# Skewing the low modes loop by one image, and near sampling's coefficients one burst ahead

**Profile.** How to read it: one execution, slowest core, us unless ns; L and a number is a source line. 1 busy time by engine, 2 the same in 40 slices (tenths; PEclk the granted TensorE clock), 3 DMA queues, 4 the chain that set the end, 5 groups by cost and what they waited for, 6 DMA issues and landing times. The chain is left out here.

```text
span 11483.3 us, 107785 instructions
## 1 busy us (share of the span) xinstructions
PE 8070.7 (70%) x36435; PEld 4368.1 (38%) x36436; DVE 6592.0 (57%) x9234; ACT 2144.9 (19%) x3096; POOL 4738.7 (41%) x2911
## 2 busy tenths in 40 slices
PE   5777773878767757757793857758497886087877
PEld 4555563555533323322231222212122221065656
DVE  3666300222238878877794857768487887433333
ACT  2333200333231001000111111111111111033332
POOL 0000004777611111117795866758387876012112
PEclk8777655878878878889896978879698997598999
DMA  4333453343332232221101101010201010923222
GB/s 78 59 59 59 68 70 55 94 117 99 92 82 55 57 64 53 57 60 28 30 1 29 25 23 31 15 39 1 53 1 31 1 30 18 193 62 85 62 76 72
DMA packets 760602, 626.42 MB, mean 55 GB/s; under 512 B 267028, under 2 KB 647103, under 8 KB 758706
## 3 DMA queue, kind: packets, MB, share of 16 engines
q1 hardware_dynamic: 683676, 566.09, 23.0%
q0 software_dynamic: 37408, 43.07, 1.5%
q10 hardware_dynamic: 39024, 10.62, 0.7%
HBM read 458.44 MB, written 161.12 MB: 54 GB/s over the span
## 5 line engine op out<-in xcount | busy, mean ns | idle before, releaser
L1598 POOL TENSOR_TENSOR df_work<-df_work 128x1024 f32<-128x1024 f32 (+1 forms) x1280 | 3065.5, 2395 | 791.2 <-DVE df_work L1657 560.2
L1657 DVE TENSOR_TENSOR df_work<-df_pmix,df_x 128x1024 f32<-128x1024 f32 (+1 forms) x1664 | 1888.8, 1172 | 352.0 <-PE df_pmix L1523 349.7
L1523 PE MATMUL df_pmix<-df_work,df_mix 32*128 32x512 f32 x6400 | 1376.5, 680 | 290.4 <-DVE df_work L1625 205.5
L1497 PE MATMUL df_pa<-df_x,df_field_taps 128*114 128x512 f32 x2304 | 1177.2, 632 | 189.2 <-PEq L43 92.5
L607 POOL DMA_INDIRECT fu_gathered<-embedding_table,fu_idx x1024 | 985.4, 962 | 400.5 <-issue 333.3
L1523 PEld LDWEIGHTS df_pmix<-df_work,df_mix 32*128 32x128 f32 x6400 | 393.8, 192 | 1218.2 <-DVE df_work L1657 762.7
L1154 POOL TENSOR_TENSOR sm_prod<-sm_prod,sm_raws 128x512 f32<-128x512 f32 x128 | 222.6, 1739 | 1525.9 <-DVE sm_prod L1146 1525.9
L1511 PE MATMUL df_pspread<-df_fields,df_spread 115*128 115x512 f32 x1536 | 770.0, 640 | 0.0
L2287 POOL TENSOR_TENSOR ci_tiles<-ci_tiles,ci_nb 128x512 f32<-128x512 f32 x128 | 133.6, 1044 | 1512.8 <-DMA ci_tiles<-map_x 1512.8
L1497 PEld LDWEIGHTS df_pa<-df_x,df_field_taps 128*114 128x114 f32 x2304 | 371.6, 181 | 938.7 <-issue 911.3
L1088 PE MATMUL sm_conv<-sm_x,sm_w 128*128 128x512 f32 x1280 | 601.0, 616 | 135.5 <-DVE sm_prod L1146 109.2
(11 more groups left out here) (461 smaller groups left out, 13011.5 us busy)
## 6 DMA issues: line engine op xcount, KB each, us to landing
ci_tiles<-map_x SPq DMA_DIRECT2D x512, 128.0 KB, 2.6
df_x<-map_x SPq DMA_DIRECT2D x18, 2112.0 KB, 21.5
fm_x<-arg_x SPq DMA_DIRECT2D x18, 2080.0 KB, 21.3
fm_xh<-arg_x SPq DMA_DIRECT2D x72, 512.0 KB, 11.4
in_x<-map_x SPq DMA_DIRECT2D x18, 2048.0 KB, 21.7
sm_x<-map_x SPq DMA_DIRECT2D x16, 2080.0 KB, 20.9
fu_x<-arg_x SPq DMA_DIRECT2D x16, 2048.0 KB, 18.7
fu_work<-arg_x SPq DMA_DIRECT2D x256, 128.0 KB
```

The source lines that it names most:

```text
L1497: last = nc.tensor.matmul(t.pa[0:FIELDS, :], t.field_taps[:, tap, :], x[:, 1 + 4 * k + ky:5 + 4 * k + ky, 1 + kx:1 + kx + W], start=(tap = ...
L1523: last = nc.tensor.matmul(t.pmix[:, (STEPS * k + j) % 2, i, :], t.mix[part][row:row + STRIP, e, :], t.coefs[row:row + STRIP, part, :], sta ...
L1598: nc.gpsimd.tensor_tensor(acc, acc, product(k, j), ALU.add).then_inc(s["pool_added"], 1)
L1657: nc.vector.tensor_tensor(out, src, shifted(k, row, col, distance, len(which)), ALU.mult).then_inc(s["mix_read"], 1)
```

**Starting point.**

- time, median of 3 runs: 11493.13 us (11484.59 to 11507.61)
- profiled execution, its own time: 11485.05 us
- its span: 11483.3 us
- PE busy: 8070.7 us (70%)
- DVE busy: 6592.0 us (57%)
- POOL busy: 4738.7 us (41%)
- ACT busy: 2144.9 us (19%)
- mean granted TensorE clock: 0.817 of full speed

**Task.**

```python
q = (xp * 100.0).astype(jnp.int32)          # xp: x with a border of 1, 'edge'
hv = sum of the 9 shifts of q in a 3x3 box
idx = (jnp.abs(hv) % NPAT_S).astype(jnp.float32).mean(axis=1).astype(jnp.int32)
lo = jnp.fft.rfft2(x, norm='ortho')[:, :, :32, :17]
mag = jnp.abs(lo).mean(axis=(1, 2, 3))
```

**Change tried.** The modes loop becomes one function, `one_block`, called once ahead of the loop for the transforms and the norm of image 0, and then eight times. A block quantises and box-sums image b, normalised with the statistics that the block before left, while TensorE transforms image b+1, whose rows were loaded a block earlier. Statistics of image b+1 stand between the box sums; its norm is finished near the block's end. ScalarE copies the modes out of PSUM unscaled, and they are scaled when they are stored. The last block of the loop transforms image 0 once more. In near sampling the coefficients of the second part are made after burst 1 in place of bursts 2 and 3, those of the next strip's first part after burst 5 in place of bursts 5 and 6; the end of the strip's sum, the reduction of the offsets' maxima, the orders of the matmuls and of ScalarE's copies move with them.

The diff, cut to its core (the vector block of the modes loop with its new lines only):

```diff
+        def pieces(x):
             flat = x[:].rearrange("p r w -> p (r w)")
-            piece = [flat[:, PIECE * n:PIECE * n + PIECE] for n in range(NP)]
+            return [flat[:, PIECE * n:PIECE * n + PIECE] for n in range(NP)]
+
+        def one_block(x, b, next_x, next_b, after_b):
+
+            piece = None if b is None else pieces(x)
             with nc.Block() as block:
                 @block.sync
                 def _(sp):
-                    next_b = (pair_of + image + 1) % B
-                    load_with_halo(nc, sp, images[1 - image], a["x"][next_b], loaded, 1)
+                    load_with_halo(nc, sp, next_x, a["x"][next_b], loaded, 1)
                     for quarter in range(4):
                         sp.wait_ge(h_done, 4 * quarter + 4)
-                        load_rows(sp, next_b, quarter)
-                    sp.wait_ge(loaded, 160)
+                        load_rows(sp, after_b, quarter)
+                    sp.wait_ge(loaded, 32)
+                    sp.wait_ge(rows_loaded, 128)
 
                 @block.tensor
                 def _(pe):
...
                             last = nc.tensor.matmul(first[:, g % 4, 96 * j:96 * j + 96], xh[:, 4 * g + j, :], basis_h[:], start=True, stop=True)
                         last.then_inc(h_done, 1)
-                        if g == 3:
-                            gn_tensor(nc, pe, st, stats_s, pair)
-                    pe.wait_ge(h_copied, C // 4)
-                    for g in range(MX // 8):
+                    pe.wait_ge(h_copied, NG)
+                    for g in range(STEPS):
                         if g >= 2:
-                            pe.wait_ge(lo_done, g - 1)
+                            pe.wait_ge(lo_copied, g - 1)
...
-                    for k in range(NCH):
-                        sum_rows(k)
-                        if k >= 2:
-                            sum_channels(k - 2)
-                    sum_channels(NCH - 2)
-                    sum_channels(NCH - 1)
+                    if b is not None:
+                        for k in range(NCH):
+                            sum_rows(k)
+                            if k >= 2:
+                                sum_channels(k - 2)
+                    gn_tensor(nc, pe, st, stats_s, pair)
+                    if b is not None:
+                        sum_channels(NCH - 2)
+                        sum_channels(NCH - 1)
 
                 @block.scalar
...
+                    def copy_w(g):
+                        act.wait_ge(w_done, g + 1)
+                        nc.scalar.copy(lo[:, :, 136 * g:136 * g + 136].rearrange("p v (x y) -> p v x y", y=MY),
+                                       second[:, g % 2, 0:272].rearrange("p (x v y) -> p v x y", v=2, y=MY)).then_inc(lo_copied, 1)
 
...
-                    for g in range(C // 4):
+                    for g in range(NG):
                         copy_h(g)
-                        if g == 7:
-                            gn_scalar(nc, act, st, stats_s)
-                        if g >= 9 and g % 2 == 1:
-                            fields((g - 9) // 2)
-                    for n in range(4, NP):
-                        fields(n)
+                        if b is not None:
+                            field(g // 3, g % 3)
+                    if b is not None:
+                        for n in range(NG, 3 * NP):
+                            field(n // 3, n % 3)
+                            if n in (21, 24, 27):
+                                copy_w((n - 21) // 3)
+                        copy_w(STEPS - 1)
+                        for k in range(NCH):
+                            turn_count(k)
+                    else:
+                        for g in range(STEPS):
+                            copy_w(g)
+                    gn_scalar(nc, act, st, stats_s)
                     act.wait_ge(chain, 2)
-                    nc.scalar.activation(sq[:, 0, :], lo[0:C, 0, :], ACT.Square).then_inc(sq_done, 1)
-                    nc.scalar.activation(sq[:, 1, :], lo[0:C, 1, :], ACT.Square).then_inc(sq_done, 1)
-                    turn_count(0)
+                    nc.scalar.activation(sq[:, 0, :], lo[0:C, 0, :], ACT.Square, scale=rstd[0:C, 0:1]).then_inc(sq_done, 1)
+                    nc.scalar.activation(sq[:, 1, :], lo[0:C, 1, :], ACT.Square, scale=rstd[0:C, 0:1]).then_inc(sq_done, 1)
                     act.wait_ge(chain, 3)
                     nc.scalar.activation(sq[:, 0, :], sq[:, 0, :], ACT.Sqrt, accum_out=st["mag"][0:C, :]).then_inc(mag_done, 1)
-                    for k in range(1, NCH):
-                        turn_count(k)
...
+
+                    def statistics(k):
+                        if k == 0:
+                            dve.wait_ge(loaded, 32)
+                        last = nc.vector.bn_stats(st["raw"][:, k, :], next_x[:, 1 + 4 * k:5 + 4 * k, 1:129])
+                        if k == 15:
+                            last.then_inc(stats_s["own"], 1)
+                    if b is not None:
+                        copy_edges()
+                        for n in range(NP):
+                            nc.vector.tensor_scalar(piece[n], piece[n], mean[:, 0:1], rstd[:, 0:1], ALU.subtract, ALU.mult).then_inc(normed, 1)
+                        for n in range(NP):
+                            truncate(n)
+                        dve.wait_ge(fields_used, NP)
+                        sum_box(0)
+                        sum_box(1)
+                        for k in range(2, NCH):
+                            sum_box(k)
+                            for n in range(3 * (k - 2), min(3 * (k - 2) + 3, 16)):
+                                statistics(n)
+                            wrap(k - 2)
+                    else:
+                        for n in range(16):
+                            statistics(n)
+                    dve.wait_ge(stats_s["own"], 1)
+                    gn_finish(nc, dve, st, stats_s)
+                    nc.vector.tensor_copy(gn[:, bass.ds(next_b, 1), 0], mean[:, 0:1])
+                    nc.vector.tensor_copy(gn[:, bass.ds(next_b, 1), 1], rstd[:, 0:1])
+                    if b is not None:
+                        wrap(NCH - 2)
+                    dve.wait_ge(lo_copied, STEPS)
+                    link(dve, chain, 1, nc.vector.tensor_scalar(st["tmp"][:, 2:3], mean[:, 0:1], -128.0, None, ALU.mult))
                     nc.vector.tensor_tensor(lo[0:C, 0, 0:1], lo[0:C, 0, 0:1], st["tmp"][0:C, 2:3], ALU.add)
                     link(dve, chain, 2, nc.vector.tensor_tensor(lo[C:P, 1, 0:1], lo[C:P, 1, 0:1], st["tmp"][C:P, 2:3], ALU.add))
+                    if b is not None:
+                        wrap(NCH - 1)
                     for v in range(2):
+                        nc.vector.tensor_scalar(modes[:, v, bass.ds(next_b, 1), :].rearrange("p b m -> p (b m)"), lo[:, v, :], rstd[:, 0:1], None, ALU.mult)
                     dve.wait_ge(sq_done, 2)
                     link(dve, chain, 3, nc.vector.tensor_tensor(sq[:, 0, :], sq[:, 0, :], sq[:, 1, :], ALU.add))
+                    if b is not None:
+                        dve.wait_ge(idx_sum, NCH)
+                        nc.vector.tensor_scalar(idxf[:], idxp[:, 0:P], 1.0 / C, -0.5 + 1.0 / 256, ALU.mult, ALU.add).then_inc(edges, 1)
+                        dve.wait_ge(edges, 3)
+                        nc.vector.tensor_scalar(indices[:, bass.ds(b, 1), :].rearrange("p b (h r) -> p (b r) h", h=2), idxf[:].rearrange("p (r h) -> p r h", h=2),
+                                                MAGIC, MAGIC, ALU.add, ALU.subtract)
                     dve.wait_ge(mag_done, 1)
...
+        with nc.Block() as block:
+            @block.sync
+            def _(sp):
+                sp.dma_start(basis_h[:], a["basis_h"]).then_inc(consts, 16)
+                for quarter in range(4):
+                    load_rows(sp, 0, quarter)
+                for dst, src in ((basis_w, "basis_w"), (pair, "pair"), (halves, "halves"), (ident, "ident")):
+                    sp.dma_start(dst[:], a[src]).then_inc(consts, 16)
+                sp.wait_ge(consts, 80)
+                sp.wait_ge(rows_loaded, 128)
+
+            @block.vector
+            def _(dve):
+                nc.vector.memset(magic[:, 0:1], MAGIC)
+                nc.vector.memset(magic[:, 1:2], 0.5 / NPAT_S - 0.5)
+        clear(nc, [rows_loaded])
+        one_block(None, None, images[0], 0, 1)
+        with nc.Fori(0, B, 2) as pair_of:
+            for image in range(2):
+                b = (pair_of + image) % B
+                one_block(images[image], b, images[1 - image], (pair_of + image + 1) % B, (pair_of + image + 2) % B)
         clear(nc, [consts])
 
 
@@ -1532,9 +1555,9 @@
                     gn_tensor(nc, pe, t.st_in, g, t.pair)
                     pe.wait_ge(g["own"], 6)
                 burst(k, 0)
+                spread(k, 1)
+                burst(k, 1)
                 fields(k + 1, (7, 8))
-                burst(k, 1)
-                spread(k, 1)
                 burst(k, 2)
```

(92 more changed lines are left out.)

**Forecast.** TensorE was taken to pace a modes-loop block from its box sums on, GpSimd most near-sampling strips. About 40 us from the modes stage and 40 us from near sampling, 80 off 11493, gave 11413 us, within 11330 to 11490.

**After the run.** New time over old: 0.9839, so faster.

The change took the time from 11491.33 us to 11310.55 us (medians of four runs each), a ratio of 0.9839 with a 95% interval of 0.9822 to 0.9857. The gain is 181 us, where 80 were forecast.

A forecast was written before the change was run, and what follows sets the result against it.

The forecast's parts named there:

- what bounds the block: Modes loop: TensorE paces the work from the box sums on; the next image's statistics, 9.60 us of VectorE, cost little there.
- a block's gain, 12 us forecast: Modes loop: box sums start 18 to 19 us earlier, block's end about 6 us longer; 12 us saved per image, 96 in eight.
- 16 row groups: Row transform in a modes-loop block: about 1.5 us per group, from 6.15 us for four, ahead of the 28.02 us column transform.
- a stretch ahead of the box sums: Start of a modes-loop block: transforms take about 57 us, box sums start from about 60 us, 18 to 19 us earlier.
- The late start of 3 us: Start of a modes-loop block: the row groups of the transform begin 3 us in.
- The block's longer end: End of a modes-loop block: the norm's chain and the mode scaling now stand there, about 6 us more.
- the extra block, 55 us net forecast: Ahead of the modes loop, without quantising or box sums: about 65 us, less some 10 us of loading no longer awaited.
- near sampling, 40 us forecast: Layer 2: GpSimd is the limit in most strips; 5 us per image recovered where VectorE fell behind, 40 us in all.
- the sum of the modes stage, 40 us forecast: Modes stage: 96 us saved over eight images, less the block added ahead of the loop, gives about 40 us.

**Why the direction was right and the size was not.**

**The main cause.** The change gained 181 us. Most of it, 128 us, is the modes loop: a block fell from 143.19 to 123.43 us, because quantising no longer waits for its own image's statistics and norm. In the third block of the loop VectorE began it 22.0 us into the block before, and begins it with the block now; from there to the box sums it took 56.6 and takes 55.0 us, so that the box sums begin 55.0 us into the block in place of 78.6. It is this that pays, and not the skew of the transforms: with the transforms put back beside their own image and only statistics and norm left one block ahead, a block took 123.41 us, and the stage ended 14.2 us earlier still, since the extra block ahead of the loop then has no transform. The modes loop changed alone took 11354.43 us (0.9891 of before), near sampling changed alone 11442.59 us (0.9967). In profiled spans these two save 128.7 and 44.9 us, together 173.6, and the whole change saves 172.5: the parts add up.

**Right: what bounds the block.** The forecast was that TensorE would pace both parts of a block and that the next image's statistics would cost little among the box sums. In the third block after the change the transforms run from 3.2 to 53.3 us into the block, and the box sums start 1.7 us later. That last wait is for VectorE, but VectorE's last pieces had come through ScalarE, which stood 3.88 us for a step of the column transform; and where TensorE starts with the block and not 3.1 to 3.2 us late, the box sums start as much earlier, 51.4 to 51.9 us in. The channel sums of successive chunks come 6.94 us apart, as before, though VectorE has the statistics between them.

**Mis-sized: a block's gain, 12 us forecast and 19.8 measured.** The forecast let TensorE start 3 us into the block, put the 16 row groups of the transform at 1.5 us each and the column transform at 28.02 us, called this 57 us (its own terms give 55.6) and let the box sums follow 3 us behind, at 60: a stretch ahead of the box sums that is 18 to 19 us shorter. It fell by 24.9 us, averaged over seven blocks. The row groups had been priced from four slow ones at the start of the old block; they took 22 us in all up to the column transform, since only the first ones came 1.7 us apart and most others 1.2. The late start of 3 us, read in the third block, is there in three of the eight blocks only, and the box sums followed 1.7 us behind. The block's longer end, forecast at 6 us, was right: 5.4. Over eight blocks the error is 62 us.

**Mis-sized: the extra block, 55 us net forecast and 30.6 measured.** The first block of the loop starts at 198.75 us in place of 168.17. The extra block takes 56.0 us (142.74 to 198.73), but it begins 25.4 us earlier than the old first block, since it needs the rows alone; the image loads while it runs. 10 us had been put down for that.

**Right in size by luck in part: near sampling, 40 us forecast.** The forecast was that GpSimd, busy all the time in most strips, would get back 5 us per image where it waits for VectorE, at the norm and in the last strip. Its additions took 45.8 us less over eight images, and 50.7 less with near sampling changed alone. That GpSimd is the limit in most strips holds: it needs 25.73 us per strip, against 25.82. But its wait at the norm did not shrink, 5.3 us on average in place of 4.8, and 34.3 of the 45.8 us come from the last three images, where GpSimd had waited for VectorE by 1.6 to 2.6 us at every half strip for a stretch ahead of the norm; the forecast had looked at the first image, which has no such waits. With the old order an image took 421.4 to 437.4 us in the three kernels that have it, and the late ones are not the same images in each; with the new order every image of three kernels took 419.0 to 421.3. Why some images fell behind is not shown.

**Not foreseen: code that moved.** Mode mixing, whose text is the same, got 31.2 us shorter. Its loop had been loaded again on each of its four turns, 34 instruction loads, and three of the eight blocks had their first products some 10 us late. After the change there were 7 loads, all in the first turn, and no late block. The kernel before with 64 waits added ahead of that loop, and nothing else, also had 7 loads and was 30.5 us shorter there (546.6 to 516.1): the place of the loop in the instruction stream is the cause. The Trainium skill, in "Runtime: NRT & Kernel Launch", "Instruction fetch mechanics", has TensorE's instructions in a 128 KiB memory refilled in 16 KiB blocks, and a taken branch to a target outside the current two pages stalling for a load. The trace agrees in that 34 loads moved 0.56 MB, about 16 KB each; where the section says that prefetch is purely sequential and no cache benefits from locality, the runs differ, since four turns of the loop took 7 loads where it lay well.

Most of this was lost again in layer 2, where the gaps between images, from GpSimd's last addition of one to its first of the next, grew by 26.9 us in all. Three of the seven grew, by 8.7 to 10.3 us each; they are those where the loop over pairs of images turns, and the other four stayed within 1.7. They grew as much with the modes loop changed alone (1051.1 us against 1023.2) and hardly with near sampling changed alone (1026.1), so they belong to the modes loop's new code and not to the new order. In the gap that was looked at, with the modes loop changed alone, TensorE's first matmuls stopped for 6.00 us for nothing that the profile names, and a 16 KB instruction load fell into that stop. That these gaps too are code loads fits this, but was not isolated.

**The step that failed** is thus the sum of the modes stage, 40 us forecast and 128 measured: the stretch ahead of a block's box sums was put 6 us too long, by too slow a row transform, a late start that most blocks do not have and too long a wait behind the transforms, and the extra block 24 us too dear. The stage accounts for 88 of the some 92 us by which the profiled gain, 172.5 us, passes the 80. The 31 us that mixing gained and the 27 that the gaps lost, both of them with code that only moved, were in no term and nearly cancel.

**What to carry to other kernels.**

When a loop's body starts with a reduction that its heavy work must wait for, move the reduction alone one turn ahead first: here that gave all of the gain per block, and skewing the transforms as well only made the block ahead of the loop longer. Price what stands ahead of a loop by when it can begin, not only by how long it is. And when a change alters the code ahead of an unrolled loop, compare the instruction loads and the first instruction of each turn in every later stage before a difference there is credited to the change: 64 waits of one engine were worth 31 us in one stage here. A stall read in one block, image or turn has to be looked for in the others before it is multiplied: the late start of 3 us was in three blocks of eight, and the waits of GpSimd that mattered were in three images of eight, not in the one that was read.

**What the runs showed of the hardware.**

The mixing loop, unrolled matmuls, ran its four turns from 7 instruction loads in one place and from 34 in another, 64 added waits away. And one VectorE operation nearly tripled while near sampling as a whole got 45.8 us shorter. The line that ends a strip's sum, before:

```profile
L1677 DVE SCALAR_TENSOR_TENSOR df_out<-df_work,df_vec x128: 750/752/1996, 5264.0 to 9673.2; 128x512 f32<-128x512 f32 x128
```

The same line after:

```profile
L1700 DVE SCALAR_TENSOR_TENSOR df_out<-df_work,df_vec x128: 750/2019/2049, 5109.1 to 9496.1; 128x512 f32<-128x512 f32 x128
```

Its median (the middle one of the three numbers, in ns) rose from 752 to 2019, now that it runs amid GpSimd's additions instead of just behind their last; near sampling changed alone showed the same 2019. The Trainium skill, in "SBUF — State Buffer", "Who interferes with whom", has VectorE and GpSimd share a pair of ports under an exclusive lock, so that a VectorE instruction with two SBUF inputs contends with a GpSimd instruction that reads SBUF. Both operations are of that kind, and the rise agrees with it.
